# Attention in one grouped TensorE order per slot, and the last layer's scores over 128 rows

**Trace summary.** The page is one execution under the profiler, slowest core; times in us unless marked ns, Lnnn a source line. Parts: engine busy times, 40 slices in busy tenths (PEclk is TensorE's granted clock), DMA queues, the critical chain, the costliest instruction groups (busy, mean ns, idle before and its releaser), DMA issues. The chain is left out here.

```text
span 2673.6 us, 45201 instructions
## 1 busy us (share of the span) xinstructions
PE 2361.2 (88%) x13784; PEld 1571.9 (59%) x13784; DVE 1768.7 (66%) x4779; ACT 1386.4 (52%) x2519; POOL 432.3 (16%) x466
## 2 busy tenths in 40 slices
PE   5888788878888888899999999999995788888878
PEld 3444455533333333599999989999994344444437
DVE  5778878877777775566566555565566656566646
ACT  2444322226767675456555556555553555565644
POOL 1111233320000000110110110010001223232321
PEclk9999888869999996799999999999997777776759
DMA  3000000000000000200000010000000000000001
GB/s 80 0 0 0 1 0 0 0 1 1 1 1 0 0 0 1 64 1 0 25 8 0 0 33 0 0 0 1 0 0 0 1 1 1 2 2 2 1 1 32
DMA packets 16331, 17.47 MB, mean 7 GB/s; under 512 B 1969, under 2 KB 10814, under 8 KB 16190
## 3 DMA queue, kind: packets, MB, share of 16 engines
q1 hardware_dynamic: 12138, 12.38, 1.6%
q10 hardware_dynamic: 4052, 3.39, 0.5%
HBM read 13.67 MB, written 2.10 MB: 6 GB/s over the span
## 5 line engine op out<-in xcount | busy, mean ns | idle before, releaser
L1444 ACT ACTIVATE a_probs<-a_bank 128x512 f32<-128x512 f32 (+3 forms) x1024 | 484.4, 521 | 328.3 <-PE a_bank L1261 323.4
L1813 PE MATMUL moe_bank<-moe_w,moe_hT 128*128 128x128 f32 x4096 | 475.5, 276 | 0.0
L1813 PEld LDWEIGHTS moe_bank<-moe_w,moe_hT 128*128 128x128 f32 x4096 | 467.3, 192 | 2.5
L1865 ACT ACTIVATE moe_hT<-moe_bank,moe_b 128x512 f32<-128x512 f32 x512 | 349.4, 689 | 219.1 <-PE moe_bank L1804 215.5
L1261 PE MATMUL a_bank<-a_q_less,a_k_st 32*128 32x512 f32 (+3 forms) x1024 | 378.2, 495 | 63.7 <-ACT a_probs L1444 46.9
L1616 DVE TENSOR_REDUCE a_maxima<-a_best_scores 128x2 f32<-128x1024 f32 x256 | 303.4, 1221 | 118.1 <-PE a_best_scores L1241 117.5
L1612 DVE CUSTOM_DVE_ANT_0 a_best_scores<-a_best_scores,a_after_q 128x512 f32<-128x512 f32 (+3 forms) x512 | 238.1, 522 | 168.4 <-PE a_best_scores L1241 165.9
L1261 PEld LDWEIGHTS a_bank<-a_q_less,a_k_st 32*128 32x128 f32 x1024 | 167.4, 213 | 208.7 <-ACT a_probs L1444 137.1
L1274 PE MATMUL a_bank<-a_probs,a_vaug 128*32 128x512 f32 (+3 forms) x2048 | 284.4, 634 | 0.8 <-ACT a_probs L1444 0.7
L1989 DVE SCALAR_TENSOR_TENSOR all_xm<-moe_bank,moe_cw,all_xm 128x128 f32 x512 | 144.0, 344 | 208.2 <-PE moe_bank L1813 208.2
L128 POOL TENSOR_TENSOR all_ln_rstd<-all_ln_var,all_minus_half 128x4 f32<-128x4 f32 x75 | 77.3, 1030 | 1079.4 <-DVE all_ln_var L117 1078.1
(11 more groups left out here) (301 smaller groups left out, 3680.7 us busy)
## 6 DMA issues: line engine op xcount, KB each, us to landing
moe_w<-L_ffn_w SPq DMA_DIRECT2D x4, 1024.0 KB, 5.3
out<-all_x SPq DMA_DIRECT2D x8, 256.0 KB, 2.3
load_raw<-L_ffn_We SPq DMA_DIRECT2D x1, 512.0 KB
all_w<-L_ffn_w ACTq DMA_DIRECT2D x2, 256.0 KB
all_w_hidden<-L_attn_W_hidden ACTq DMA_DIRECT2D x1, 256.0 KB
load_raw<-L_attn_qkv_w SPq DMA_DIRECT2D x1, 192.0 KB
load_raw<-L_attn_W_qkv SPq DMA_DIRECT2D x1, 192.0 KB
load_raw_int<-L_ffn_w_gate SPq DMA_DIRECT2D x1, 192.0 KB, 11.9
```

The costliest lines, as they stand in the source:

```text
L1444: act.activation(probs[kt][:, h, rows(kt)], bank[:, rows(kt)], ACT.Exp, scale=SCALE)\
L1813: last = pe.matmul(bank[:, t * P:(t + 1) * P], hT[e % 2][:, f, t * P:(t + 1) * P], w2[wpar][:, e, f, :], start=(f == 0), stop=(f == F - 1))
L1865: act.activation(hT[e % 2][:, f, :], bank[:, :], ACT.Gelu, bias=b1[par][:, e * F + f:e * F + f + 1]).then_inc(to_act.free, 1)
```

**Old kernel.**

- median of 3 runs: 2664.29 us (2660.89 to 2668.87)
- the profiled execution: 2675.33 us, span 2673.6 us
- mean granted TensorE clock: 0.891
- PE / PEld / DVE / ACT / POOL busy: 88% / 59% / 66% / 52% / 16% of the span
- layer 2's attention, from its first E to its last values: 587 to 1088 us
- layer 3's attention, likewise: 2077 to 2594 us

**Reference program.**

```python
# layer 2: 16 heads of 8 features, every token sees every token
scores = jnp.einsum('bhnd,bhmd->bhnm', q, kk) * scale
out = jnp.einsum('bhnm,bhmd->bhnd', jax.nn.softmax(scores, axis=-1), v)
# layer 3: the same sizes, q and k normalized per head, and causal
dot = jnp.einsum('bqhs,bkhs->bhqk', q, k) * scalefactor
dot = jnp.where(causal, -jnp.inf, dot)
out = jnp.einsum('bhqk,bkhs->bqhs', jax.nn.softmax(dot, axis=-1), v)
```

**Patch.** PE's order in a slot becomes, in both layers: at kt = 3 the single job, then S0, E0, E1, values, E2, S1, E3 (in layer 3 at kt = 2 E3 before S1), the stack or MO, and at kt < 2 the single job. ACT's and DVE's orders and the lists follow. `values` is no longer cut in halves (the second half was always empty), and in layer 3 `probs[kt]` holds only the columns in use. In layer 3 `k_st` has two buffers instead of four. A new program on SP waits for each k stack and copies it by four DMAs of 32 partitions into `k_one[g]`, a tile [128, 4, 512] per group that POOL zeroes once in its set-up: head h's 32 rows lie in column block h and all other rows there stay zero. `scores` and `maximum` of layer 3 take all 128 rows, of `k_one` on one side and of `q_less` or `q_st` on the other. PE waits for `k_in` ahead of a group's first maximum, ACT ahead of writing a `k_st` buffer again. Layer 2 keeps its 32-row tiles.

```diff
@@ -1018,22 +1018,14 @@
...
-                names.append(("E", g, kt, 0))
-                if kt == 0 and stacks:
-                    names.append(("QS", g))
-                if kt == 1 and stacks:
-                    names.append(("KS", g))
-                if kt == 3:
-                    names += job
-                names += [("E", g, kt, 1), ("E", g, kt, 2), ("E", g, kt, 3)]
-                if kt < 2:
-                    names += job
+                stack = [("QS", g)] if kt == 0 and stacks else [("KS", g)] if kt == 1 and stacks else []
+                exps = [("E", g, kt, h) for h in range(H4)]
+                names += (job if kt == 3 else []) + exps + stack + (job if kt < 2 else [])
@@ -1041,12 +1033,8 @@
-                if unit:
-                    names.append(("S", g, kt, 0))
-                if kt == 2:
-                    names.append(("MO", g))
-                if unit:
-                    names.append(("S", g, kt, 1))
+                names += [("S", g, kt, 0), ("S", g, kt, 1)] if unit else []
+                names += [("MO", g)] if kt == 2 else []
@@ -1065,10 +1053,11 @@
-        k_st = [sb(f"k_st{g}", [P, N], F32R) for g in range(G)]
+        k_st = [sb(f"k_st{g}", [P, N], F32R) for g in range(2 if causal else G)]
+        k_one = [sb(f"k_one{g}", [P, H4, N], F32R) for g in range(G)] if causal else None
...
-        probs = [sb(f"probs{i}", [P, H4, N]) for i in range(T)]
+        probs = [sb(f"probs{i}", [P, H4, N - P * i if causal else N]) for i in range(T)]
...
@@ -1236,10 +1225,17 @@
                 qt, h0, h1 = heads_of(n)
+                if causal and n == 0:
+                    ub = 0 if kind == "ahead" else b + int(name[1] + 2 >= G)
+                    pe.wait_ge(k_in[ug], 16 * H4 * (ub + 1))
                 bank = best.open(pe, kind, b, *name)
                 for i, h in enumerate((h0, h1)):
-                    last = pe.matmul(bank[:, i, 0:keys(qt)], q_st[ug][32 * h:32 * h + 32, qt * P:(qt + 1) * P],
-                                     k_st[ug][32 * h:32 * h + 32, 0:keys(qt)], start=True, stop=True)
+                    if causal:
+                        last = pe.matmul(bank[:, i, 0:keys(qt)], q_st[ug][:, qt * P:(qt + 1) * P],
+                                         k_one[ug][:, h, 0:keys(qt)], start=True, stop=True)
+                    else:
+                        last = pe.matmul(bank[:, i, 0:keys(qt)], q_st[ug][32 * h:32 * h + 32, qt * P:(qt + 1) * P],
+                                         k_st[ug][32 * h:32 * h + 32, 0:keys(qt)], start=True, stop=True)
                 last.then_inc(best.full, 1)
@@ -1258,25 +1254,25 @@
                 bank = open_score(kind, b, "E", g, kt, h)
-                pe.matmul(bank[:, rows(kt)], k_st[g][32 * h:32 * h + 32, kt * P:(kt + 1) * P],
-                          q_less[g % 2][32 * h:32 * h + 32, rows(kt)], start=True, stop=True).then_inc(score.full, 1)
-            def values(kind, b, par, g, kt, half):
-                columns = halves(kt)[half]
-                if half == 0:
-                    if kt == 0:
-                        pe.wait_ge(pv_free, b * G + (g + 1))
-                    if causal:
-                        pe.wait_ge(past_only, (b * G + g) * T + (kt + 1))
-                    score.done(pe, kind, b, "E", g, kt, 3)
-                if columns is not None:
-                    for h in range(H4):
-                        last = pe.matmul(pv[32 * h:32 * h + 32, columns], vaug[par][:, kt, H4 * g + h, :],
-                                         probs[kt][:, h, columns], start=(kt == 0 and half == 0),
-                                         stop=(kt == T - 1 and (half == 1 or halves(kt)[1] is None)),
-                                         skip_group_check=True)
-                    if half == 1 or halves(kt)[1] is None:
-                        last.then_inc(pv_round, 1)
+                if causal:
+                    last = pe.matmul(bank[:, rows(kt)], k_one[g][:, h, kt * P:(kt + 1) * P],
+                                     q_less[g % 2][:, rows(kt)], start=True, stop=True)
+                else:
+                    last = pe.matmul(bank[:, rows(kt)], k_st[g][32 * h:32 * h + 32, kt * P:(kt + 1) * P],
+                                     q_less[g % 2][32 * h:32 * h + 32, rows(kt)], start=True, stop=True)
+                last.then_inc(score.full, 1)
+            def values(kind, b, par, g, kt):
+                if kt == 0:
+                    pe.wait_ge(pv_free, b * G + (g + 1))
+                if causal:
+                    pe.wait_ge(past_only, (b * G + g) * T + (kt + 1))
+                score.done(pe, kind, b, "E", g, kt, 3)
+                for h in range(H4):
+                    last = pe.matmul(pv[32 * h:32 * h + 32, rows(kt)], vaug[par][:, kt, H4 * g + h, :],
+                                     probs[kt][:, h, weights(kt, rows(kt))], start=(kt == 0), stop=(kt == T - 1),
+                                     skip_group_check=True)
+                last.then_inc(pv_round, 1)
@@ -1334,34 +1330,34 @@
                         value = valued(kind, b, par, g, kt)
-                        scores(kind, b, g, kt, 0)
+                        if kt == 3:
+                            whole()
                         if unit[0]:
                             maximum(kind, b, *unit[0], "S", g, kt, 0)
+                        scores(kind, b, g, kt, 0)
+                        scores(kind, b, g, kt, 1)
+                        if value:
+                            values(*value)
+                        scores(kind, b, g, kt, 2)
+                        if causal and kt == 2:
+                            scores(kind, b, g, kt, 3)
+                        if unit[1]:
+                            maximum(kind, b, *unit[1], "S", g, kt, 1)
+                        if not (causal and kt == 2):
+                            scores(kind, b, g, kt, 3)
                         if kt == 0 and stacks:
...
                             stack(kind, b, "KS", g, *stacks)
-                        if kt == 3:
-                            whole()
-                        scores(kind, b, g, kt, 1)
                         if kt == 2:
...
                                                 b * G + (g - 1) if group_before(kind, g) else None)
-                        scores(kind, b, g, kt, 2)
-                        if value:
-                            values(*value, 0)
-                        if unit[1]:
-                            maximum(kind, b, *unit[1], "S", g, kt, 1)
-                        scores(kind, b, g, kt, 3)
-                        if value:
-                            values(*value, 1)
                         if kt < 2:
...
                 for kt in range(T - LAG, T):
-                    values("last", NB - 1, 1, G - 1, kt, 0)
-                    values("last", NB - 1, 1, G - 1, kt, 1)
+                    values("last", NB - 1, 1, G - 1, kt)
                 turn_maxima_and_out("end", 0, 0, None, NB * G - 1)
@@ -1388,12 +1384,15 @@
-            def copy_stack(kind, b, name, job_g, ug):
+            def copy_stack(kind, b, name, job_g, ug, k_sent=None):
                 bank = score.filled(act, kind, b, name, job_g)
+                if causal and name == "KS" and k_sent is not None:
+                    act.wait_ge(k_in[(ug - 2) % G], k_sent)
                 if name == "QS":
...
                 else:
-                    act.activation(k_st[ug][:, :], bank[:, :], ACT.Identity, bias=k_ones[:, :]).then_inc(score.free, 1)
+                    act.activation(k_st[ug % len(k_st)][:, :], bank[:, :], ACT.Identity, bias=k_ones[:, :]).then_inc(score.free, 1)
...
@@ -1441,7 +1440,7 @@
-                            act.activation(probs[kt][:, h, rows(kt)], bank[:, rows(kt)], ACT.Exp, scale=SCALE)\
+                            act.activation(probs[kt][:, h, weights(kt, rows(kt))], bank[:, rows(kt)], ACT.Exp, scale=SCALE)\
@@ -1455,19 +1454,19 @@
+                        if kt == 3:
+                            whole()
                         act.wait_ge(pv_round, (b * G + g) * T + (kt + 1))
                         exp(0)
-                        if kt == 0 and stacks is not None:
-                            copy_stack(kind, b, "QS", g, stacks)
-                        if kt == 1 and stacks is not None:
-                            copy_stack(kind, b, "KS", g, stacks)
-                        if kt == 3:
-                            whole()
                         exp(1)
...
                             copy_out(b * G + (g - 1))
+                        if kt == 0 and stacks is not None:
+                            copy_stack(kind, b, "QS", g, stacks)
+                        if kt == 1 and stacks is not None:
+                            copy_stack(kind, b, "KS", g, stacks, 16 * H4 * (b + (2 if g == 3 else 1)))
                         if kt < 2:
...
@@ -1506,6 +1505,8 @@
                 if causal:
+                    for g in range(G):
```

(20 more changed lines are left out.)

16 lines of the change are left out of this document (7 added, 9 removed).

**After the run.** Run time went down by 4.2%.

The kernel after takes **2547.87 us** in the median of 10 runs (2540.77 to 2555.53); the kernel before, beside it, 2661.85 us (2644.44 to 2670.30, 10 runs). The ratio is 0.9582, 95% interval 0.9557 to 0.9607: 114 us less. The forecast was 2511 us, 153 less, with a range of 2450 to 2600. The profiled execution of after took 2540.67 us (span 2538.9), the one shown of before 2675.33.

The account below looks back on a forecast made before the run. PE was taken to bound layer 3, at half clock more than half the time; layer 2 was nearer balance, slowed by PE's order. Terms -80 (layer 2), -77 (layer 3), +4 (set-up) give -153 from 2664.29: 2511 us, range 2450 to 2600.

Parts of the forecast that it names:

- set-up: Layer 3's set-up: POOL's zeroing of four tiles delays DVE's selections and normalizing steps by 0 to 7.2 us, taken as 4.
- the term for the slots: Layer 3: PE needs 11.2 us per group of four slots at full clock, 32 x 11.2 = 358 us.
- The slower rival: Layer 3's clock stays at 1.2 GHz, so its serial matmuls cost 169 us more, 2757 us in all; chance 0.09.
- 8 x 5.1 = 41 us: Layer 3, batch ends: PE idles 5.1 us in each of eight while ACT makes the head norm's factors, untouched by the change.
- 358 + 33 = 391: Layer 3: 358 us of PE's slot work plus 33 us (0 to 70) for handovers between PE, ACT and DVE.
- layer 3's step: Layer 3: 128-row scores and maxima bring the full clock, 517 to 440 us, 77 less (156 less to 46 more).
- Layer 2's term: Layer 2: the new order cuts a slot from 3.65 to 3.15 us, the stage from 501 to 421, 80 less (0 to 120).
- one round falls away, 0.43 us a slot: Layer 2's slots: row-tiled matmuls stand in two places instead of three, saving one round of 0.43 us a slot.
- What is late next is DVE: Layer 2's slots: PE would need 3.04 us, just over DVE's 2.84; late maxima hold up scores, so 3.15 was taken.
- half of the ends and half clock: Layer 2: of the 34 us that ends and half clock cost before, half was left in the forecast.
- the first spread was to be covered: Layer 3's set-up: DVE's own lateness gives 3.7 us of cover for the first DMA spread's 2.3 us.
- The splits' wait on POOL: Layer 3, batch starts: the first split waits for POOL's scaled heads, about 1 us late, 8 us in all (0 to 20).

Follow-up runs that it names:

- e2: The kernel before with only layer 3's scores and maxima over 128 rows, the zeroed tiles and the DMAs, in the old order: 2612.17 us, ratio 0.9834.
- e3: The kernel before plus 192 extra 128-row matmuls in layer 3 whose results nobody reads: 2639.89 us, ratio 0.9937 to the kernel before.
- e1: The kernel after with layer 3's scores and maxima kept over 32 rows, no zeroed tiles or DMAs, so the new order alone: 2543.49 us, ratio 0.9596.
- e9: e4 with layer 2's exponentials over half of the columns from the second sequence on, output changed: 2504.01 us in one execution.
- e10: e4 with layer 2's maxima over half of the keys from the second sequence on and its exponentials' factor 0, output changed: 2526.84 us in one execution.
- e4: The kernel after with DVE making the split's low part ahead of the first maximum in two slots of a batch, both layers: 2533.16 us, ratio 0.9551.
- e5: e4 with only the scores of layer 3 over 128 rows, its maxima over 32: 2606.94 us, ratio 0.9815 to the kernel before.
- e6: e4 with only the maxima of layer 3 over 128 rows, its scores over 32: 2586.34 us, ratio 0.9727 to the kernel before.
- e8: e4 with POOL's zeroing of the four tiles moved behind its work for the second sequence's norm: 2525.92 us in one execution.

**Why the prediction was right, and where it was not.**

| step | forecast | measured |
|---|---|---|
| layer 2 | 501 to 421, -80 us | 437.9: -63 in the two profiles shown; -45 to -47 against the 484.7 and 482.6 us that the same code took in e2 and e3 |
| layer 3 | 517 to 440, -77 us | 441.5, -75.5 |
| set-up | +4 us | +4.3, and -3.8 when undone |
| sum | -153 us | -114 by the medians |

The two profiles shown lie 134.7 us apart, 21 more than the medians, since the one of before is 13.5 us above its median and the one of after 7.2 us below.

**Sign and mechanism of layer 3: right; its total in part by luck.** The rows bring the clock (e2: 0.71 to 0.95 in the old order), and the term for the slots holds. In the group of four slots farthest from a batch's end, group 2, the slots take 2.80, 2.73, 3.78 and 2.30 us at full clock, 11.6 in all for 11.2 forecast, and groups 1 and 3 take 12.5 and 11.9. The slower rival (no change of clock, 2757 us) is refuted by the grant of 0.96. But PE's waits in after's layer 3 include these two:

```profile
PE a_bank L1258 <- ACT a_probs L1443: 20.5, 9, 3.6
PE a_bank L1211 <- POOL a_qk L1163: 12.5, 5, 5.0
```

All but one of the first row's nine waits are a batch's, 2.1 to 3.6 us each. For them the prediction counted 8 x 5.1 = 41 us, from the one batch of the earlier trace rows; most batches of before lose 2.6 to 3.3 us there. What is left of the stage, 441.5 - 20.5 - 12.5 = 408.5 us, was 358 + 33 = 391 in the sum. So one term was 20 us too high and another 17 too low, and they cancel. (A tenth of 358 would also have been 36 us, not 33.)

**What layer 3's step did not see** is how much of its gain the order brings without the rows. The prediction let the clock depend on the rows alone; e1 shows the order alone takes the stage to 443 us at a grant of 0.80. The number was right, the credit was not: the rows' own share beside the order is nothing that these runs can tell from zero.

**Layer 2's term was mis-sized.** The slot came out at 3.36 us (122 slots; 3.61 before), not 3.15. The step "one round falls away, 0.43 us a slot" fails: it holds where the banks are free, and in slots with a stack copy the second score waits for ACT's last exponential. "What is late next is DVE" fails with it: by e9 and e10 it is ACT in ten slots of sixteen, and DVE in three of the four with the turned maxima; e4 shows a third wait, for the low part, that no step named. By slots at full clock it is 128 x (3.61 - 3.36) = 32 us where 128 x (3.65 - 3.15) = 64 were forecast, and that is most of the 39 us by which the sum is off. The other part of the term, half of the ends and half clock, came: beside 128 slots at full clock, e2's layer 2 has 484.7 - 128 x 3.58 = 26 us (112 slots) and after's 437.9 - 128 x 3.36 = 8, 18 us less for 16 forecast.

**The set-up** is right in size. One step in it missed: the first spread was to be covered, and DVE waits 0.76 us for it. In the slots no row of after shows PE waiting for a spread, as forecast.

**The splits' wait on POOL**, forecast as 8 us (0 to 20), is the 12.5 us of the second row above.

**What to carry to other kernels.**

Two edits that attack the same stage can be substitutes: cost each alone as well as both, because here either gave most of the 75 us. Where a few banks go round between two engines, a round of matmuls is only as wide as the last bank freed; look at whose instruction frees it before counting a round as gone. Keep matmuls of one height together, and choose the height per stretch: 128-row ones where the granted clock falls, 32-row ones beside each other elsewhere.

**What the runs showed of the hardware that was not expected.**

More matmuls did not make a stage longer: with 192 more its grant was 0.83 for 0.71 and the whole kernel 0.6% faster (e3). A change of height between neighbouring matmuls costs 0.1 to 0.2 us at full clock (steps of 0.33 to 0.43 for 0.23), so that a round with both heights takes 1.19 to 1.50 us where either height alone takes 0.44 or 1.03 (e5, e6). POOL's zeroing stretches DVE's normalizing steps by half (3.86 us in after for 2.58 in e8) and leaves its steps with two inputs at 1.23 us (e8).
